# Feed-forward preparation of the first block moved into the first drain body, and the second unit's products placed ahead of the last output

### What is the reference?

```python
h = layernorm(x) * (1 + ca) + sa
x = x + ga * delta_rule(h)          # conv of 4 taps, l2-normed q and k, per token:
                                    #   dv = beta * (v - k S);  S = decay * S + k dv;  o = q S
                                    #   out = rmsnorm(o) * norm_w * silu(h W_z);  y = out W_out
h = layernorm(x) * (1 + cb) + sb
f = silu(h @ w_gate) * (h @ w_up)   # 1024 hidden values
f = keep_the_two_largest_of_each_four(abs(f), f)
x = x + gb * (f @ w_down)
```

### What does the change do?

The operations of block 0's feed-forward input move, on all engines, from the first call of `last_bodies` (and the end of `body`) to places inside the last `body`. Their input tiles get other places (`e_b` for x, `kn` for the gates) and other PSUM banks (2 and 3), and are loaded earlier. PoolE runs them behind its recurrence work. The gate product of unit 0 moves ahead of the key state, the up product ahead of the last turn; unit 1's gate and up products, its silu and its hidden product, and unit 0's magnitude, compare and count stand in the last call of `last_bodies`. The last step's `gate_output` goes from PoolE to VectorE.

```diff
         # SyncE
+            sp.wait_ge(sig("knt_ps"), STEPS)
+            sp.dma_start(gates_0, gate_store[0:BG, 0:C].unsqueeze(0).broadcast_to([P, BG, C])).then_inc(sig("f_g0"), 16)
+            sp.wait_ge(sig("at"), STEPS)
+            sp.wait_ge(sig("pt"), STEPS)
+            load_inputs(0)
...
-            load_inputs(0)
+            load_inputs(1)
...
         # PoolE, end of body
+                if s1 and not s0:
                     for j in range(TL):
                         add_input(j)
+                    for j in range(TL):
                         hidden_rstd(j)
                     hidden_low(0)
                     hidden_low(1)
+
+            def last_bodies(s0, s1, s2, s3):
+                if s2:
+                    gate_output(s3)
+                output_scale(s3)
+                scaled_output(s3)
+                if s2:
+                    scaled_low(s2)
+                    hidden_low(2)
+                    hidden_low(3)
                 if not s2:
                     add_input(TL)
                     hidden_rstd(TL)
...
         # TensorE, body: behind z_rows(0, s1)
+                    if not s0:
+                        turn_hidden(0)
+                        turn_hidden(1)
...
         # TensorE, body: behind z_rows(1, s1)
+                    if not s0:
+                        turn_hidden(2)
+                        turn_hidden(3)
                     residue(s1)
...
         # TensorE, last_bodies
                 if not s2:
                     gate(1)
+                    up(1)
                 if s2:
                     refine(s2)
                     first_values(s2)
+                    gate(0)
                     key_state(s2)
                     first_output(s2)
-                    turn_hidden(0)
-                    turn_hidden(1)
                 bank_turn_output(0, s0, s3)
                 turn_output(0, s3)
                 if s2:
                     query_state(s2)
                     second_values(s2)
-                    turn_hidden(2)
-                    turn_hidden(3)
+                    up(0)
                 bank_turn_output(1, s0, s3)
...
                 if s2:
                     second_output(s2)
-                    gate(0)
                 bank_output(1, s0)
                 project_output(1, s3)
-                if s2:
-                    up(0)
 
             all_steps(pe, body, last_bodies)
-            up(1)
...
         # ScalarE, body
                     z_tanh(0, s1)
+                    if not s0:
+                        hidden_turned(0)
+                        hidden_turned(1)
...
         # ScalarE, last_bodies
-                if not s2:
-                    gate_silu(0)
-                if s2:
-                    up_weights_high(0, 2)
+                if s2:
+                    hidden_turned(2)
                     refined(s2)
-                    up_weights_high(2, 4)
+                    hidden_turned(3)
                     first_scaled(s2)
                     scaled_high(s2)
                     first_kept(s2)
+                    up_weights_high(0, 2)
                     first_output(s2)
-                    hidden_turned(0)
-                    hidden_turned(1)
+                    up_weights_high(2, 4)
+                if not s2:
+                    magnitude(0)
+                    gate_silu(1)
                 output_high(0, s3)
+                if s2:
+                    gate_silu(0)
                 if s2:
                     query_part(s2)
...
         # VectorE, body, each under "if not s0"
                     level_rows(1, s1)
+                        for j in range(TL):
+                            gated(j)
+                        gate_weights_low(0)
+                        gate_weights_low(1)
                     level_rows(2, s1)
                     second_rest(s2)
+                        gate_weights_low(2)
+                        gate_weights_low(3)
                     output_low(0, s3)
                     level_rows(3, s1)
-                        gate_weights_low(0)
-                        gate_weights_low(1)
+                        hidden_stats(0)
+                        hidden_stats(1)
                     output_low(1, s3)
                     add_output(0, s3)
                     second_output(s2)
+                        hidden_normed(0)
+                        hidden_normed(1)
+                        hidden_stats(2)
+                        hidden_stats(3)
                     level_rows(4, s1)
                     output_sums(s2)
+                        hidden_normed(2)
+                        hidden_normed(3)
...
                     z_gate(0, s1)
                     correction(s1)
                     z_gate(1, s1)
-                        for j in range(TL):
-                            gated(j)
...
         # VectorE, last_bodies
                 if s2:
-                    for j in range(TL):
-                        hidden_stats(j)
-                    for j in range(TL):
-                        hidden_normed(j)
                     up_weights_low(0)
                     up_weights_low(1)
+                    second_rest(s2)
                 if not s2:
+                    gate_output(s3)
+                    compare(0)
                     hidden_stats(TL)
-                    hidden_product(0)
-                if s2:
-                    second_rest(s2)
+                    count(0)
+                    hidden_product(1)
+                output_low(0, s3)
+                if s2:
                     up_weights_low(2)
                     up_weights_low(3)
-                output_low(0, s3)
+                    hidden_product(0)
                 output_low(1, s3)
                 add_output(0, s3)
```

More of the change, by code:

```diff
@@ L194, in adaln_deltanet_ffn @@
         gates_f = sol[:, 0:4].rearrange("p i n -> p (i n)").rearrange("p (g c) -> p g c", c=C)
-        x_f = [v[:, i].rearrange("p t v d -> p (t v d)").rearrange("p (t c) -> p t c", c=C) for i in range(2)]
+        x_v = [v[:, i].rearrange("p t v d -> p (t v d)").rearrange("p (t c) -> p t c", c=C) for i in range(2)]
+        x_f = [flat(e_b[:])[:, 0:1024].rearrange("p (t c) -> p t c", c=C), x_v[0], x_v[1], x_v[0]]
+        gates_0 = kn[:].rearrange("p r t s -> p (r t s)")[:, 0:BG * C].rearrange("p (g c) -> p g c", c=C)
         xn_f = w_raw[:, 0:WCOLS].rearrange("p (t c) -> p t c", c=C)
@@ L345, in load_inputs @@
             def load_inputs(b):
-                sp.dma_start(x_f[b % 2], x_t[b]).then_inc(sig(f"f_x_{b % 2}"), 16)
+                sp.dma_start(x_f[b], x_t[b]).then_inc(sig(f"f_x_{b % 2}"), 16)
             def load_gates(dst, kind, half):
@@ L367, in _ @@
             sp.wait_ge(sig("u0_ps"), STEPS)
-            load_inputs(1)
+            load_inputs(2)
             sp.wait_ge(sig("o1_ps"), STEPS)
-            load_gates(gates_a, 0, 1).then_inc(sig("f_ga"), 16)
+            load_gates(gates_a, 0, 1).then_inc(sig("f_gb"), 16)
             for half in range(2):
@@ L373, in _ @@
             for j in range(NT):
-                if j % TL == 0 and j // TL + 2 < NB:
-                    need(sp, "x2_ready", j + TL)
-                    load_inputs(j // TL + 2)
+                if j == 0:
+                    sp.wait_ge(sig("x2_ready"), 2 * TL)
+                    load_inputs(3)
                 sp.wait_ge(sig("yo_ready"), j + 1)
@@ L560, in add_input @@
                 pool.wait_ge(sig(f"f_x_{j // TL % 2}"), (j // TL // 2 + 1) * 16)
-                gp.tensor_tensor(y_acc[:, j], y_acc[:, j], x_f[j // TL % 2][:, j % TL], ALU.add).then_inc(sig("x2_ready"), 1)
+                gp.tensor_tensor(y_acc[:, j], y_acc[:, j], x_f[j // TL][:, j % TL], ALU.add).then_inc(sig("x2_ready"), 1)
             def hidden_rstd(j):
@@ L609, in body @@
                     decay_beta(s0)
-            def last_bodies(s0, s1, s2, s3):
-                gate_output(s3)
-                if s2:
+                if s1 and not s0:
                     for j in range(TL):
                         add_input(j)
-                if not s2:
-                    hidden_low(2)
-                    hidden_low(3)
-                output_scale(s3)
-                if s2:
-                    scaled_low(s2)
-                scaled_output(s3)
-                if s2:
                     for j in range(TL):
@@ L1135, in turn_hidden @@
                 pe.wait_ge(sig("xn"), NT + j + 1)
-                bk = bank[7 - j // 2] if j < TL else bank[1]
+                bk = bank[2 + j // 2] if j < TL else bank[1]
                 if j < TL:
-                    pe.wait_ge(sig("x_ready"), STEPS * NL)
-                    pe.wait_ge(sig("xt_ready"), STEPS * NL)
-                    pe.wait_ge(sig("yt"), STEPS)
+                    pe.wait_ge(sig("iv"), STEPS)
+                    pe.wait_ge(sig("pt"), STEPS)
+                    pe.wait_ge(sig("at"), STEPS)
+                    pe.wait_ge(sig("vv"), STEPS * 2)
+                    pe.wait_ge(sig("kx"), STEPS)
```

(54 more changed lines are left out.)

### What does the profiler show before the change?

The page is one execution under the profiler, slowest core; times in us unless marked ns, Lnnn a source line. Parts: engine busy times, 40 slices in busy tenths (PEclk is TensorE's granted clock), DMA queues, the critical chain, the costliest instruction groups (busy, mean ns, idle before and its releaser), DMA issues.

```text
span 2000.0 us, 63702 instructions
## 1 busy us (share of the span) xinstructions
PE 1941.2 (97%) x24518; PEld 1653.2 (83%) x24518; DVE 1794.8 (90%) x2906; ACT 1742.2 (87%) x3591; POOL 1376.1 (69%) x958
## 2 busy tenths in 40 slices
PE   6699999999999999999999999999999999997899
PEld 5478888888888888888888888888888888886787
DVE  7789999999999999999999999999999999985897
ACT  7599999999999999999999999999999999896332
POOL 5467777777777777777777777777777777764452
PEclk9799999999999999999999999999999999998999
DMA  3000000000000000000000000000000000003000
GB/s 120 11 24 2 3 24 3 24 3 23 3 24 3 24 3 23 3 3 24 3 24 3 24 3 24 3 24 2 3 24 3 24 3 3 24 2 116 7 28 22
DMA packets 17741, 35.76 MB, mean 18 GB/s; under 512 B 5788, under 2 KB 14236, under 8 KB 15140
## 3 DMA queue, kind: packets, MB, share of 16 engines
q1 hardware_dynamic: 17444, 31.68, 4.6%
HBM read 29.04 MB, written 2.64 MB: 16 GB/s over the span
## 4 chain that ended last, share of the span: by engine, by line
PE 92%; DVE 3%; issue 2%; ACT 2%; POOL 1%; DMA 0%; SPq 0%; POOLq 0%; DVEq 0%; ACTq 0%
PE bank L650 81%; PE bank L653 10%; DVE cc L1846 1%; DMA osq<-in_x 0%; ACT yl L1302 0%; DVE yl L1914 0%; ACT y_acc L1287 0%; POOL go L538 0%; DVE b_le L1711 0%; POOL y_acc L561 0%; DVE cols L1805 0%; DVE oss L1953 0%; POOL osq L510 0%; POOL f_small L569 0%; DVE ae L1885 0%
## 5 line engine op out<-in xcount | busy, mean ns | idle before, releaser
L1846 DVE SCALAR_TENSOR_TENSOR cc<-bank,wc,cc 128x510 f32<-128x510 f32 (+2 forms) x768 | 558.8, 740 | 10.5 <-ACT cc L1337 0.8
L650 PE MATMUL bank<-h,w 128*128 128x512 f16 (+1 forms) x1920 | 419.7, 359 | 1.2 <-DVE zg L1959 0.9
L650 PEld LDWEIGHTS bank<-h,w 128*128 128x128 f16 x1920 | 173.7, 98 | 134.8 <-issue 2.5
L1422 ACT ACTIVATE inv<-bank 128x512 f16<-128x512 f32 x384 | 244.7, 637 | 15.9 <-PE bank L650 15.9
L482 POOL TENSOR_TENSOR rn<-n2m,mhalf 128x4 f32<-128x4 f32 x64 | 64.5, 1007 | 274.7 <-DVE n2m L1859 274.7
L1427 ACT ACTIVATE invT<-bank 128x512 f16<-128x512 f32 x384 | 246.5, 642 | 1.6 <-PE bank L650 1.6
L1914 DVE TENSOR_TENSOR yl<-bank,mask 128x512 f16<-128x512 f32 x320 | 218.9, 684 | 8.0 <-PE bank L650 7.9
L650 PE MATMUL bank<-inv,a 128*128 128x64 f16 (+1 forms) x3584 | 218.3, 197 | 3.0 <-ACT inv L1422 3.0
L1337 ACT ACTIVATE cc<-bank,wc 128x512 f32<-128x512 f32 x256 | 177.8, 695 | 30.1 <-PE bank L650 30.1
L650 PEld LDWEIGHTS bank<-inv,a 128*128 128x128 f16 x3584 | 180.9, 98 | 15.1 <-ACT inv L1422 4.1
L650 PE MATMUL bank<-w,goT 128*128 128x256 f16 x1536 | 190.6, 274 | 2.0 <-DVE goT L1966 2.0
(11 more groups left out here) (229 smaller groups left out, 5486.6 us busy)
## 6 DMA issues: line engine op xcount, KB each, us to landing
w_raw<-in_wh SPq DMA_DIRECT2D x15, 1032.0 KB, 4.7
v<-in_x SPq DMA_DIRECT2D x4, 512.0 KB, 4.1
out<-sol SPq DMA_DIRECT2D x16, 128.0 KB, 1.7
moving<-rank_store SPq DMA_DIRECT2D x64, 8.0 KB
standing<-rank_store SPq DMA_DIRECT2D x64, 8.0 KB
w_raw<-in_wgate SPq DMA_DIRECT2D x1, 1024.0 KB, 5.0
cc<-in_wup SPq DMA_DIRECT2D x1, 1024.0 KB, 4.7
pt<-gate_store SPq DMA_DIRECT2D x2, 512.0 KB, 4.1
```

Of the source, the lines that this page charges most:

```text
L650: return mm(o_, l_, r_, start=start, stop=stop, skip_group_check=True)
L1422: A(lefts(inv[:, ring(s)], l), halves(bL[0], l), ACT.Copy).then_inc(sig("x_ready"), 1)
L1846: V.scalar_tensor_tensor(dst, src, wc[:, par(s), i, 3 - j:4 - j], dst, ALU.mult, ALU.add).then_inc(sig(f"conv{i}"), 1)
```

### What were the times without the change?

| | before |
|---|---|
| median of 3 runs | 2005.51 us (2004.9 to 2010.05) |
| profiled execution, its time | 2001.69 us |
| its span | 2000.0 us |
| PE busy | 1941.2 us (97%) |
| DVE busy | 1794.8 us (90%) |
| ACT busy | 1742.2 us (87%) |
| POOL busy | 1376.1 us (69%) |
| chain that ended last | PE 92%, DVE 3%, issue 2%, ACT 2%, POOL 1% |

### What was expected?

VectorE was taken to fill the feed-forward loop, with engines waiting in turn in the drain ahead of it. 4 - 5.5 - 3.8 - 3 = -8.3 us, a little lost to new waits, gave 1998 us, 8 times in 10 between 1989 and 2006.

### Faster or slower?

Change in run time: -0.2%.

| | before | changed |
|---|---|---|
| median of 13 runs | 2006.34 us | 2003.48 us |
| ratio of changed to before, 95% interval | | 0.998 (0.9971 to 0.999) |
| profiled execution, its time | 2001.69 us | 2004.2 us |
| its span | 2000.0 us | 2002.5 us |

The changed kernel is faster by 0.2%, 0.1 to 0.29% by the interval, where 0.4% was forecast. One of its 13 runs, a slow one with a mean granted TensorE clock of 0.656, took 2817.81 us; it is left out of the ratio.

The account below looks back on a forecast made before the run.

Parts of the forecast that it names:

- The side: Whole kernel: faster by over 0.3% at chance 0.68, within 0.3% at 0.23, slower by over 0.3% at 0.09.
- The first drain body becomes 4 us longer: First drain body: statistics and normalisations between inversion levels, conversions and a later gate output put the inversion 4 us later.
- a z gate that waits for PoolE: First drain body: VectorE's z gate awaits PoolE's gate output of step 62, now behind two low halves; within the 4 us.
- The second body becomes 5.5 us shorter: Second drain body: first gate product fills TensorE's 4.59 us wait, residual no longer follows four normalisations; about 5.5 us saved.
- The last scaled output comes 3.8 us earlier: Last output: gate output (2.36 us) and two low halves (1.48 us) leave the path to its scaled output; 3.8 us saved.
- The head of the loop gives 3 us: Scaled output to first select, 16.4 us: compare, count and unit 1's product move into waits for the last output; 3 off.
- the danger: Head of the loop: the moved operations now stand before the low half of the last output; given as reason for 3 off.
- That the end moves as the first select does: Feed-forward loop: VectorE is busy 89.25 of 90 us, so its length stays and the end moves with the first select.

### Why was the prediction wrong?

It forecast 1998 us, by four steps that add up to 8.3 us; the measured change is 0.2%, 2.9 us between the medians, and 0.7 us in the drain of the two traces. The side was right, the size was not. Each step is judged on the time from the squares of step 61, a point that both kernels reach by the same operations.

**The first drain body becomes 4 us longer** (four statistics, four normalisations, ScalarE's conversions, a z gate that waits for PoolE). This step failed, and it is the main cause: the body became 8.0 us longer (34.64 to 42.68 us up to the first values). The statistics and normalisations that I had added up are not what costs: with them on 16 of 256 columns the body lost 0.25 us. The z gate was not held either: it starts 5.4 us behind level 4's masked product, and 5.6 us behind it before. What I left out of the sum is what stands ahead of level 2, one of the six levels of the inversion: four gated products and two weight halves on VectorE. There the kernel before had 2.15 us of idle time; they took 7.4 us (5.09 and 2.33 us), because PoolE worked beside them nearly all the time, and level 2 came 5.0 us later. With PoolE's neighbouring operations cut to a few columns, and VectorE's work whole, they took 1.49 and 1.29 us, and the growth of the body fell from 8.0 to 3.1 us. (The kernel then took 1998.89 us. That this is near the forecast is chance, as PoolE's work is cut there.) So about 5 of the 8 us go with PoolE's work beside them, and with the lower clock that follows from it: 2.9 us at level 2, and 2.1 us between levels 3 and 4, where the clock no longer falls. The Trainium skill (GPSIMD Engine Reference, 1. Specifications) says that PoolE shares its SBUF interfaces with VectorE and that VectorE's instructions with two SBUF inputs contend for them. The traces agree: the two products have two SBUF operands each and stretch from 1.49 to 5.09 us and from 1.29 to 2.33 us, while the masked products, which read PSUM and SBUF, take 0.68 or 0.69 us everywhere, also beside PoolE.

The wait that this made was also paid on TensorE's clock: behind 4.16 us of waiting the granted clock was 0.50 (1811.04 to 1815.04 us), the lower of its two levels, and 0.65 in the next 4 us; before it had been 1.00 there. What this costs is seen between two traces with the same operations in this body: with a mean clock of 0.66 in the 10 us from 18 us behind the mark it took 42.68 us, and with 0.83 it took 41.64 us. With only the two weight halves moved behind level 3 the mean was 0.83 too, and 2.3 us less at level 2 gave 2.3 us less at the first values against the second of these traces. So 1.0 us of the clock's price is shown, by one pair of traces; all of it, down from a clock of 1.00, is about 2 us by an estimate from that pair (0.34 less clock is twice 0.17). It is a part of the 5 us above.

What is left, 3.1 us, may be a matter of order; no run shows it alone. With the gated products moved behind level 2 and the two weight halves behind level 3, and the clock at 1.00, the body was still 4.7 us longer than in the kernel before: level 3 waited in place of level 2, for products that still ran in part beside PoolE.

**The second body becomes 5.5 us shorter.** It became 3.9 us shorter (20.70 to 16.76 us from first values to last squares). The mechanism is in the trace: the 4.59 us wait ahead of the key state is 0.56 us, the first gate product runs in the gap, and the clock stays at 1.00 where it had been 0.60 (1825 to 1830 us) and 0.69 (the next 10 us). Why 1.6 us are missing was not tried; the trace has TensorE waiting 1.88 us ahead of the up product for a low half of the up weights, and the silu with its table load (1.28 us) now stands ahead of ScalarE's part of the queries.

**The last scaled output comes 3.8 us earlier**, as the gate output (2.36 us) and two low halves (1.48 us) leave PoolE's way. Right in size and mechanism: 3.7 us (8.23 to 4.50 us from the last squares to the scaled output). Made alone in the kernel before, this part gave 3.6 us at the end of the kernel and a ratio of 0.9979 (0.9967 to 0.999).

**The head of the loop gives 3 us**, as compare, count and the product of unit 1 move into waits for the last output. It gave 1.3 us (16.44 to 15.16 us from the scaled output to the first select). This step failed too, by 1.7 us. I named the danger, that they stand before the low half of the last output, and counted them as a gain all the same. Compare fits into the wait; count and product do not: the low half of the last output started 3.3 us after its input was there, 2.9 us of them for count and product. TensorE's clock fell to 0.50 in its wait of 4.39 us (it was 0.50 from 1860 to 1865 us), and the scaled output was stretched too, 2.49 us instead of 1.90, beside compare, which reads both its operands from SBUF. With count and product behind the two low halves the kernel took 2000.2 us, and 3.7 us of the 4.7 us by which its drain is shorter belong to that move.

Sum of the measured parts: 8.0 - 3.9 - 3.7 - 1.3 = -0.9 us at the first select, and -0.7 us at the end, against -8.3 us. That the end moves as the first select does was right for the change. The medians show 2.9 us (2.0 to 5.8 by the interval), 1 us or more beyond the traced pair. A part may be the clock in the first body, which makes 1.0 us between two traces; what the rest is stays open.

### What carries over to other kernels?

Before work is put into an idle gap of an engine, look at what its neighbour does in that gap: an idle VectorE beside a full PoolE is not free for operations with two operands in SBUF, here 0.37 us became 1.27 us each on average. Lay the operations that are moved against the gap in front of the next operation that others wait for, not against the sum of the engine's idle time: 7.4 us went into a gap of 2.15 us, and count and product stood ahead of a low half whose own input had been there for 3.3 us. And measure the parts of a large reordering one by one: here a gain of 9 us was real and 8 us of it were given back in the first drain body.

### What did the runs show of the hardware?

- VectorE products with both tensors in SBUF: 128x256, four in 1.49 us with PoolE nearly still and in 5.09 us beside full PoolE operations, 0.94 to 2.1 us each; 128x512, two in 1.28 and in 2.33 us. PoolE's own scaled output stretched from 1.90 to 2.08 us beside them and to 2.49 us beside compare, whose 128x256 part took 2.12 us, against 0.42 us in the loop. The price goes with PoolE's work: beside input additions alone, which began 0.5 us behind them, four gated products took 2.48 us.
- TensorE's granted clock fell to 0.50 inside waits of 4.16 and 4.39 us. The length of the last wait does not settle it: with the weight halves moved the clock fell to 0.50 just behind a wait of 1.90 us, and it stayed at 1.00 at waits of 1.83 us (PoolE's neighbours narrow) and 1.80 us (gated products moved too). Nor is the moment fixed: behind the same wait of 4.16 or 4.17 us the next eight products of 64 columns took 0.61 us in one trace and 0.41 us in another, where the clock fell only behind the wait and stayed low for 3.4 us instead of 6.8. That made 1.0 us at the end of this body.
- The time up to the drain varies by 6.5 us over the eight traces (1785.49 to 1792.01 us at the mark), with the same operations up to there, and 5.8 us of this are there at the same squares operation of an early step (419.29 to 425.08 us). It is more than the whole effect of the change. Only the distance from a common mark made the parts comparable.
